# A gated cross-attention and routed low-rank kernel on eight cores: the order of its opening rewritten on every engine

## The chip, the cores and the metric

The kernel runs on the eight cores of one Trainium2 chip. Each core takes four of the 32 batches, and no core talks to another. A time is the device time of the slowest core in microseconds (us). A profile is of one execution; its span goes from the first to the last instruction of the slowest core.

The names of the engines: PE is TensorE's matmul side and PEld its weight loads, DVE is VectorE, ACT is ScalarE, POOL is GpSimd, SP is SyncE, which here only issues transfers.

## What is computed

```
x = x + tanh(g_xattn) * xattn(layernorm(x), ctx)     # x 32x64x512, ctx 32x64x128
x = x + tanh(g_ffn)   * ffn(layernorm(x))

xattn(u, c): q = Wq u ; k = Wk c ; v = Wv c           # 64x64 weights over the channels
             attention = softmax(q^T k / sqrt(64))    # 512 x 128 for a batch
             out = Wskip u + v attention^T
ffn(h):      scores = h Wr^T                          # 64 experts
             gates = softmax over the 16 largest scores, 0 elsewhere
             out = 2 * sum over experts of gate * B (A h)      # rank 16
```

All inputs and the output are float32.

## The kernel before

**Tiles.** Two batches of 64 channels fill the 128 partitions, so a core has two tiles of x, each 128x512 (tile 0 and tile 1). The weights Wq, Wk, Wv and Wskip are laid out as block diagonals of 128x128: `qk` holds two of them, `vs` holds Wv, Wskip and the two gate scalars.

**Opening.** Both products with Wq and Wk are folded into one matrix. PE makes M from `qk` (line 796), ACT copies it with the scale into `qk_bd` (line 382), PE multiplies it with the context (G, line 801), and ACT copies G into the block-diagonal `g_bd` (line 389). DVE takes the statistics of a tile of x in two halves (`statistics`, line 439), adds eps and aggregates (`mean`), POOL raises the variance to the power -1/2 (line 273), and DVE writes the normalised tile `xn` (`normalize`, line 450). The energies of a tile are four products E(t, q) of a chunk of 128 columns of `xn` with `g_bd` (`energies`, line 663). For each chunk DVE takes the maxima (`largest`), ACT the exponentials with their sums (`exps`, line 340, two activations), DVE the reciprocals (`reciprocals`), and POOL divides (`divide`, line 283). PE turns the probabilities (line 688), ACT or DVE copies them to SBUF, and PE multiplies them with the values (`attend`, line 700) into the bank that already holds the product with Wskip (`skip`, line 673). The values are V = Wv ctx (`value`, line 647), scaled on DVE by tanh(g) (line 590); Wskip is scaled by tanh(g) on POOL into `skip_w` (line 271).

**Then** the second layernorm, turning of x, the hidden products with A (lines 762 to 772), the choice of the 16 largest scores on DVE, the products with B (lines 640 to 642), and the stores. A and B are split into a high and a low part, a_hi and a_lo, on ACT and POOL; `low_a0` (line 299) is the first of these subtractions on POOL, `high_a0` the copy on ACT ahead of it.

**Order.** The program is written engine by engine, each in a fixed order with waits on semaphores; nothing is scheduled automatically. So a waiting instruction holds all that is behind it on its engine. On PE the order is: 24 dummy products (`keep_busy`, line 792, bf16 ones that nobody reads), M, 8 dummies, G for both tiles, V(0), E(0, 0..3), V(1), skip of tile 0, E(1, 0..3), then the turns. V(0) waits for `vs`. On POOL: constants, deviation of tile 0, then `skip_w` (waits for `vs` and for tanh), the deviation of tile 1, `low_a0(0)`, then the divisions. On DVE the statistics of tile 1 stand ahead of the first maxima, and `normalize(1)` stands after the second. On ACT tanh and `high_a0(0)` stand ahead of all the exponentials. ACT's first activation is the copy to `qk_bd`; the load of ACT's function table is put ahead of it.

**Transfers.** SP issues qk, the second half of x tile 0, vs, the halves of A's first group, Wr, the rest of A, and B. ACT issues the first half of x tile 0, ctx, and x tile 1 as one transfer of 256 KB.

Of the kernel before, what the change touches and what calls it, by code (L numbers as in the profile page):

```python
# [20 lines left out]
def build_program(batches, C, N, M, K, RANK):  # L21
# [26 lines left out]
    def sb(name, shape, dt=F32):  # L48
        return stack.enter_context(nc.sbuf_tensor(name, shape, dt))
# [4 lines left out]
    def sem(name):  # L54
        return stack.enter_context(nc.semaphore(name))

    def sems(name, count=TILES):
        return [sem(f"{name}{n}") for n in range(count)]
# [14 lines left out]
    b_lo = sb("b_lo", [P, KR_CHUNKS, N], F32R)  # L73
    ident = sb("ident", [P, P])
    tanh_g = sb("tanh_g", [P, 2])
    qk_bd = sb("qk_bd", [P, P])


# [81 lines left out]


    x0_in = sems("x0_in", 2)
    x1_in = sem("x1_in")
    ctx_in = sem("ctx_in")
    qk_in = sem("qk_in")
    vs_in = sem("vs_in")
# [64 lines left out]
    with stack, nc.Block() as block:  # L231

        @block.sync
        def _(sp):
            sp.dma_start(qk[:], qk_d).then_inc(qk_in, 16)
            sp.dma_start(x[0][:, N // 2:N], x_d[0, :, N // 2:N]).then_inc(x0_in[1], 16)
            sp.dma_start(vs[:], vs_d).then_inc(vs_in, 16)
            for s in range(2):
                chunks = slice(s * HALVES, (s + 1) * HALVES)
                sp.dma_start(a_raw[:, 0, chunks], a_d[0, :, chunks]).then_inc(a0_in[s], 16)  # L240
            sp.dma_start(wr_raw[:], wr_d).then_inc(wr_in, 16)
            for g in range(1, GROUPS):
                sp.dma_start(a_raw[:, g], a_d[g]).then_inc(a_in[g], 16)
            for g in range(GROUPS):
                sp.dma_start(b_raw[:, 2 * g:2 * g + 2], b_d[g]).then_inc(b_in[g], 16)

            for t in range(TILES):
                for n in range(2):
                    cols = slice(n * N // 2, (n + 1) * N // 2)
                    sp.wait_ge(result_made[t], n + 1)  # L250
                    sp.dma_start(out_d[t, :, cols], result[t][:, cols]).then_inc(stored, 16)
            sp.wait_ge(stored, 16 * 2 * TILES)

        @block.gpsimd
        def _(pool):
# [7 lines left out]
            pool.wait_ge(constants_made, 4)  # L263
            nc.gpsimd.tensor_tensor(fold[:], ident[:, 0:K], ident[:, K:2 * K], ALU.add).then_inc(constants_made, 1)

            for t in range(TILES):
                if t == 1:

                    pool.wait_ge(vs_in, 16)
                    pool.wait_ge(tanh_made, 1)  # L270
                    nc.gpsimd.tensor_scalar(skip_w[:], ws_bd, tanh_g[:, 0:1], None, ALU.mult).then_inc(skip_w_made, 1)
                pool.wait_ge(ln1_step[t], 4)
                nc.gpsimd.tensor_tensor(rstd[t][:], mean_var[t][:, 1:2], minus_half[:], ALU.pow).then_inc(rstd_made[t], 1)

            def deviation_x1(t):
                pool.wait_ge(squared[t], 1)
# [4 lines left out]
            def divide(t, q):  # L281
                pool.wait_ge(rec_made[t], q + 1)
                nc.gpsimd.tensor_tensor(prob_n[t][:, q], prob[t][:, q], prob_rec[t][:, q].unsqueeze(2).to_broadcast([P, 2, M]),  # L283
                                        ALU.mult).then_inc(norm_made[t], 1)
# [11 lines left out]
            def low_a0(s):  # L296
                chunks = slice(s * HALVES, (s + 1) * HALVES)
                pool.wait_ge(a0_hi_made, s + 1)
                nc.gpsimd.tensor_tensor(a_lo[:, 0, chunks], a_raw[:, 0, chunks], a_hi[:, 0, chunks].bitcast(F32), ALU.subtract).then_inc(a_lo_made, 1)

            low_a0(0)
            for t in range(TILES):
                for q in range(CHUNKS if t < TILES - 1 else CHUNKS - 1):
                    divide(t, q)
            pool.wait_ge(wr_hi_made, 1)
            nc.gpsimd.tensor_tensor(wr_hl[:, :, 1], wr_raw[:], wr_hl[:, :, 0].bitcast(F32), ALU.subtract).then_inc(wr_lo_made, 1)
            low_a0(1)
# [8 lines left out]
        def _(act):  # L316
            act.dma_start(x[0][:, 0:N // 2], x_d[0, :, 0:N // 2]).then_inc(x0_in[0], 16)
            act.dma_start(ctx[:], ctx_d).then_inc(ctx_in, 16)
            act.dma_start(x[1][:, 0:N], x_d[1]).then_inc(x1_in, 16)

            def split_a(g):
                act.wait_ge(a_in[g], 16)
# [2 lines left out]
            def high_a0(s):  # L325

                chunks = slice(s * HALVES, (s + 1) * HALVES)
                act.wait_ge(a0_in[s], 16)
                nc.scalar.activation(a_hi[:, 0, chunks], a_raw[:, 0, chunks], ACT.Copy).then_inc(a0_hi_made, 1)
# [6 lines left out]
            def exps(t, q):  # L336

                act.wait_ge(max_made[t], q + 1)
                for b in range(2):
                    w = nc.scalar.activation(prob[t][:, q, b, :], ps_e[t][q][:, b * M:(b + 1) * M], ACT.Exp,  # L340
                                             bias=minus_max[t][:, q, b:b + 1], accum_out=prob_sum[t][:, q, b:b + 1])
                w.then_inc(exp_made[t], 1)
# [42 lines left out]
            for t in range(TILES):  # L385
                act.wait_ge(g_made[t], 1)
                for b in range(2):
                    own = slice(b * C, (b + 1) * C)
                    w = nc.scalar.activation(g_bd[own, t, b, :], ps_g[t][own, 0:M], ACT.Copy)
                w.then_inc(g_copied[t], 1)  # L390
            act.wait_ge(vs_in, 16)
            nc.scalar.activation(tanh_g[:], g_both, ACT.Tanh).then_inc(tanh_made, 1)
            high_a0(0)
            for t in range(TILES):
                for q in range(CHUNKS):
                    exps(t, q)
            act.wait_ge(wr_in, 16)
            nc.scalar.activation(wr_hl[:, :, 0], wr_raw[:], ACT.Copy).then_inc(wr_hi_made, 1)
            high_a0(1)
            copy_pt(1, 0)  # L400
            copy_pt(1, 1)
            copy_pt(1, 2)
# [26 lines left out]
        def _(dve):  # L429
            nc.vector.memset(g_bd[:], 0.0).then_inc(zeroed, 1)  # L430

            def statistics(t):

                for s in range(2):
                    if t == 0:
                        dve.wait_ge(x0_in[s], 16)
                    elif s == 0:
                        dve.wait_ge(x1_in, 16)
                    nc.vector.bn_stats(stats[t][:, s, :], x[t][:, s * N // 2:(s + 1) * N // 2]).then_inc(ln1_step[t], 1)  # L439

            def mean(t):
# [135 lines left out]
            mean(0)  # L577
            normalize(0, slice(0, P))
            normalize(0, slice(P, N))
            statistics(1)  # L580
            mean(1)
            largest(0, 0)
            largest(0, 1)
            normalize(1)
            largest(0, 2)
            reciprocals(0, 0)
            largest(0, 3)
            dve.wait_ge(v_made, 1)
            dve.wait_ge(tanh_made, 1)
            nc.vector.tensor_scalar(v[:].rearrange("p t c -> p (t c)"), ps_v[:, 0:TILES * P], tanh_g[:, 0:1], None, ALU.mult).then_inc(v_copied, 1)  # L590
            reciprocals(0, 1)
            largest(1, 0)
            reciprocals(0, 2)
            largest(1, 1)
            reciprocals(0, 3)
            largest(1, 2)
            reciprocals(1, 0)
            largest(1, 3)
# [38 lines left out]
        def _(pe):  # L637
# [153 lines left out]
                for _ in range(count):  # L791
                    nc.tensor.matmul(unused[:, 0:P], ones, ones, start=True, stop=True)  # L792

            keep_busy(24, bank[7])
            pe.wait_ge(qk_in, 16)
            nc.tensor.matmul(ps_m[:, 0:P], wk_bd, wq_bd, start=True, stop=True).then_inc(m_made, 1)
            keep_busy(8, bank[7])
# [1 line left out]
            pe.wait_ge(ctx_in, 16)  # L799
            for t in range(TILES):  # L800
                nc.tensor.matmul(ps_g[t][:, 0:M], qk_bd[:], ctx[:, t, :], start=True, stop=True).then_inc(g_made[t], 1)
            value(0)
            for q in range(CHUNKS):
                energies(0, q)
            value(1)
            skip(0, 0)
            skip(0, 1)
# [92 lines left out]
```

## Time and profile before

| | us |
|---|---|
| three runs of the kernel | 60.74, 61.33, 62.0 (median 61.33) |
| span of the profiled execution, slowest core (core 1) | 59.3 |
| spans of the eight cores in it | 56.9 to 59.3 |
| PE busy on core 1 | 46.7 (79%) |
| DVE, ACT, POOL busy on core 1 | 34.4, 25.8, 24.5 |

The page gives the span of the profiled execution and no time of its own beside it; a run's time also holds what lies ahead of the first and behind the last instruction. The median of the runs is 2.0 us above this span. How to read the page: an engine's busy share is a mean over stages, and PE, the busiest, is idle in four places: in the opening, twice in the middle (near 32 to 35 us and 42 to 44 us), and at the end. The chain that ended last goes through PE for 59% of the span and through one transfer, that of `vs`, for 12%.

### The profile page before, as it was taken

How to read it: one execution, taken by the hardware profiler on the slowest of the kernel's cores; microseconds unless marked ns; L12 is line 12 of the kernel's file. 1: busy time of each engine (PE TensorE's matmuls, PEld its weight loads, DVE VectorE, ACT ScalarE, POOL GpSimd, SP SyncE). 2: the span in 40 equal slices, each digit the busy share in tenths (PEclk: the TensorE clock that was granted, in tenths of full speed). 3: DMA queues.
4: the chain of work that ended last, by engine and by line, in shares of the span. 5: the costliest groups of instructions: out<-in, count | busy, mean ns of one | idle time of the engine just before them, and what ended most of it. 6: DMA issues, size and time to landing. Idle time of an engine off the chain costs nothing.

```text
span 59.3 us, 1136 instructions; the slowest of 8 cores (56.9 to 59.3 us)
## 1 busy us (share of the span) xinstructions
PE 46.7 (79%) x323; PEld 41.5 (70%) x323; DVE 34.4 (58%) x86; ACT 25.8 (44%) x71; POOL 24.5 (41%) x31
## 2 busy tenths in 40 slices
PE   2965407999999999999999039999039999999920
PEld 2944307878865657799997029999049999999910
DVE  1107405496479368813999999999998600502020
ACT  0007461689199788998499007950006100000000
POOL 3400304654497960069999910799900000000000
PEclk9999955556999999999999975599997569999998
DMA  0399689999899610000000000000000000050202
GB/s 0 74 281 119 160 263 342 323 348 332 265 362 346 268 66 11 0 0 0 0 0 0 0 0 11 0 0 6 0 0 0 0 0 0 0 177 11 88 0 88
DMA packets 2886, 5.84 MB, mean 99 GB/s; under 512 B 320, under 2 KB 1600, under 8 KB 2880
## 3 DMA queue, kind: packets, MB, share of 16 engines
q1 hardware_dynamic: 2448, 5.24, 28.5%
q10 hardware_dynamic: 432, 0.52, 3.4%
q8 instruction: 3, 0.05, 0.3%
q14 instruction: 3, 0.02, 0.1%
HBM read 5.24 MB, written 0.52 MB: 97 GB/s over the span
## 4 chain that ended last, share of the span: by engine, by line
PE 59%; issue 12%; DMA 12%; DVE 10%; SPq 1%; DVEq 0%
DMA vs_sb<-vs 12%; PE bank L663 9%; PE bank L640 7%; PE bank L641 7%; PE bank L642 7%; DVE hgt_lo L562 5%; PE bank L767 4%; PE bank L700 4%; PE bank L688 4%; PE bank L673 4%; PE bank L714 2%; PE bank L772 2%; PE bank L762 2%; PE bank L647 2%; PE bank L732 2%
## 5 line engine op out<-in xcount | busy, mean ns | idle before, releaser
L640 PE MATMUL bank<-b_hi,hgt_hi 128*128 128x256 f32 x32 | 9.7, 303 | 2.3 <-DVE hgt_lo L562 2.3
L641 PE MATMUL bank<-b_lo,hgt_hi 128*128 128x256 f32 x32 | 9.6, 301 | 0.0
L642 PE MATMUL bank<-b_hi,hgt_lo 128*128 128x256 f32 x32 | 9.5, 298 | 0.0
L640 PEld LDWEIGHTS bank<-b_hi,hgt_hi 128*128 128x128 f32 x32 | 6.7, 210 | 2.5 <-issue 2.5
L289 POOL TENSOR_TENSOR a_lo<-a_raw,a_hi 128x1024 fp32r<-128x1024 f32 x3 | 7.1, 2383 | 0.0
L294 POOL TENSOR_TENSOR b_lo<-b_raw,b_hi 128x1024 fp32r<-128x1024 f32 x2 | 5.6, 2810 | 3.2 <-ACT b_hi L334 3.1
L642 PEld LDWEIGHTS bank<-b_hi,hgt_lo 128*128 128x128 f32 x32 | 6.8, 212 | 0.0
L641 PEld LDWEIGHTS bank<-b_lo,hgt_hi 128*128 128x128 f32 x32 | 6.8, 212 | 0.0
L573 DVE TENSOR_TENSOR result<-bank,signed_x 128x256 f32<-128x256 f32 x4 | 1.6, 424 | 8.6 <-PE bank L642 8.6
L340 ACT ACTIVATE prob<-bank,minus_max 128x128 f32<-128x128 f32 x16 | 5.7, 370 | 1.9 <-DVE minus_max L454 1.9
L663 PE MATMUL bank<-g_bd,xn 128*128 128x256 f32 x16 | 5.5, 506 | 0.0
L767 PE MATMUL bank<-xft_lo,a_hi 128*128 128x256 f32 x32 | 5.3, 318 | 0.0
L283 POOL TENSOR_TENSOR prob_n<-prob,prob_rec 128x256 f32<-128x256 f32 x7 | 4.2, 612 | 2.8 <-DVE prob_rec L466 2.8
L772 PE MATMUL bank<-xft_hi,a_lo 128*128 128x256 f32 x32 | 4.9, 300 | 0.0
L379 ACT ACTIVATE hgt_hi<-hg 128x512 fp32r<-128x512 f32 x4 | 2.5, 632 | 5.6 <-DVE hg L556 5.6
L562 DVE TENSOR_TENSOR hgt_lo<-hg,hgt_hi 128x512 fp32r<-128x512 f32 x4 | 4.7, 1224 | 0.2 <-ACT hgt_hi L379 0.2
L767 PEld LDWEIGHTS bank<-xft_lo,a_hi 128*128 128x128 f32 x32 | 4.9, 225 | 0.0
L792 PE MATMUL bank<-const-bfloat16-1.0 128*128 128x128 bf16 x39 | 3.9, 275 | 1.1 <-PEq L32 1.1
L663 PEld LDWEIGHTS bank<-g_bd,xn 128*128 128x128 f32 x16 | 4.1, 263 | 0.7
L762 PE MATMUL bank<-xft_hi,a_hi 128*128 128x256 f32 x32 | 4.5, 284 | 0.1
L439 DVE BATCH_NORM_STATS2 stats<-x_sb 128x6 f32<-128x256 f32 x4 | 1.6, 423 | 5.1 <-DMA x_sb<-x 5.1
L772 PEld LDWEIGHTS bank<-xft_hi,a_lo 128*128 128x128 f32 x32 | 4.5, 212 | 0.0
(88 smaller groups left out, 90.7 us busy)
## 6 DMA issues: line engine op xcount, KB each, us to landing
b_raw<-b SPq DMA_DIRECT2D x4, 512.0 KB, 11.9
a_raw<-a SPq DMA_DIRECT2D x3, 512.0 KB, 9.4
a_raw<-a SPq DMA_DIRECT2D x2, 256.0 KB, 8.0
out<-result SPq DMA_DIRECT2D x4, 128.0 KB, 1.7
x_sb<-x ACTq DMA_DIRECT2D x1, 256.0 KB, 7.5
vs_sb<-vs SPq DMA_DIRECT2D x1, 129.0 KB, 7.1
x_sb<-x ACTq DMA_DIRECT2D x1, 128.0 KB, 3.3
qk_sb<-qk SPq DMA_DIRECT2D x1, 128.0 KB, 3.1
```

The source lines that it names most:

```text
L283: nc.gpsimd.tensor_tensor(prob_n[t][:, q], prob[t][:, q], prob_rec[t][:, q].unsqueeze(2).to_broadcast([P, 2, M]), ALU.mult).then_inc(norm_ ...
L289: nc.gpsimd.tensor_tensor(a_lo[:, g], a_raw[:, g], a_hi[:, g].bitcast(F32), ALU.subtract).then_inc(a_lo_made, 1)
L294: nc.gpsimd.tensor_tensor(b_lo[:, own], b_raw[:, own], b_hi[:, own].bitcast(F32), ALU.subtract).then_inc(last_b_lo_made, 1)
L340: w = nc.scalar.activation(prob[t][:, q, b, :], ps_e[t][q][:, b * M:(b + 1) * M], ACT.Exp, bias=minus_max[t][:, q, b:b + 1], accum_out=pro ...
L562: nc.vector.tensor_tensor(hgt_lo[:, own].rearrange("p j n -> p (j n)"), hg[:, g], hgt_hi[:, own].rearrange("p j n -> p (j n)").bitcast(F32 ...
L640: nc.tensor.matmul(dst, hi_l, hi_r, start=start, stop=False)
L641: nc.tensor.matmul(dst, hi_l, lo_r, start=False, stop=False)
L642: return nc.tensor.matmul(dst, lo_l, hi_r, start=False, stop=stop)
L663: nc.tensor.matmul(ps_e[t][q][:, 0:2 * M], xn[t][:, q * P:(q + 1) * P], g_bd[:, t].rearrange("p b m -> p (b m)"), start=True, stop=True).t ...
L762: nc.tensor.matmul(dst, a_hi[:, g, c, own], xft_hi[:, c], start=n == 0 and c == 0, stop=False)
L767: nc.tensor.matmul(dst, a_hi[:, g, c, own], xft_lo[:, c], start=False, stop=False)
L772: w = nc.tensor.matmul(dst, a_lo[:, g, c, own], xft_hi[:, c], start=False, stop=n == 1 and c == CHUNKS - 1)
```

## The change

On PE four more dummies stand at the start, fourteen new ones behind G, and V(0) moves behind the four energies of tile 0, next to V(1). On ACT an exponential of one constant column follows the issues of the transfers; tanh moves behind the exponentials of two chunks, and both `high_a0` stand between the exponentials of tile 0 and those of tile 1. On POOL, `skip_w` moves behind the first division, the deviation of tile 1 behind the second, and `low_a0(0)` behind the fourth. On DVE all four maxima of tile 0 and one reciprocal come ahead of the statistics of tile 1, and `normalize(1)` comes after the scaling of V. x tile 1 is two transfers of 128 KB, the first half third on ACT's queue, the second half third on SP's, ahead of `vs`; each half has its semaphore.

```diff
--- before.py
+++ after.py
@@ -73,6 +73,7 @@
     b_lo = sb("b_lo", [P, KR_CHUNKS, N], F32R)
     ident = sb("ident", [P, P])
     tanh_g = sb("tanh_g", [P, 2])
+    table_warm = sb("table_warm", [P, 1])
     qk_bd = sb("qk_bd", [P, P])
 
 
@@ -160,7 +161,7 @@
 
 
     x0_in = sems("x0_in", 2)
-    x1_in = sem("x1_in")
+    x1_in = sems("x1_in", 2)
     ctx_in = sem("ctx_in")
     qk_in = sem("qk_in")
     vs_in = sem("vs_in")
@@ -234,6 +235,7 @@
         def _(sp):
             sp.dma_start(qk[:], qk_d).then_inc(qk_in, 16)
             sp.dma_start(x[0][:, N // 2:N], x_d[0, :, N // 2:N]).then_inc(x0_in[1], 16)
+            sp.dma_start(x[1][:, N // 2:N], x_d[1, :, N // 2:N]).then_inc(x1_in[1], 16)
             sp.dma_start(vs[:], vs_d).then_inc(vs_in, 16)
             for s in range(2):
                 chunks = slice(s * HALVES, (s + 1) * HALVES)
@@ -263,14 +265,14 @@
             pool.wait_ge(constants_made, 4)
             nc.gpsimd.tensor_tensor(fold[:], ident[:, 0:K], ident[:, K:2 * K], ALU.add).then_inc(constants_made, 1)
 
-            for t in range(TILES):
-                if t == 1:
-
-                    pool.wait_ge(vs_in, 16)
-                    pool.wait_ge(tanh_made, 1)
-                    nc.gpsimd.tensor_scalar(skip_w[:], ws_bd, tanh_g[:, 0:1], None, ALU.mult).then_inc(skip_w_made, 1)
+            def deviation_x(t):
                 pool.wait_ge(ln1_step[t], 4)
                 nc.gpsimd.tensor_tensor(rstd[t][:], mean_var[t][:, 1:2], minus_half[:], ALU.pow).then_inc(rstd_made[t], 1)
+
+            def scale_skip():
+                pool.wait_ge(vs_in, 16)
+                pool.wait_ge(tanh_made, 1)
+                nc.gpsimd.tensor_scalar(skip_w[:], ws_bd, tanh_g[:, 0:1], None, ALU.mult).then_inc(skip_w_made, 1)
 
             def deviation_x1(t):
                 pool.wait_ge(squared[t], 1)
@@ -298,10 +300,16 @@
                 pool.wait_ge(a0_hi_made, s + 1)
                 nc.gpsimd.tensor_tensor(a_lo[:, 0, chunks], a_raw[:, 0, chunks], a_hi[:, 0, chunks].bitcast(F32), ALU.subtract).then_inc(a_lo_made, 1)
 
+            deviation_x(0)
+            divide(0, 0)
+            scale_skip()
+            divide(0, 1)
+            deviation_x(1)
+            divide(0, 2)
+            divide(0, 3)
             low_a0(0)
-            for t in range(TILES):
-                for q in range(CHUNKS if t < TILES - 1 else CHUNKS - 1):
-                    divide(t, q)
+            for q in range(CHUNKS - 1):
+                divide(1, q)
             pool.wait_ge(wr_hi_made, 1)
             nc.gpsimd.tensor_tensor(wr_hl[:, :, 1], wr_raw[:], wr_hl[:, :, 0].bitcast(F32), ALU.subtract).then_inc(wr_lo_made, 1)
             low_a0(1)
@@ -316,7 +324,8 @@
         def _(act):
             act.dma_start(x[0][:, 0:N // 2], x_d[0, :, 0:N // 2]).then_inc(x0_in[0], 16)
             act.dma_start(ctx[:], ctx_d).then_inc(ctx_in, 16)
-            act.dma_start(x[1][:, 0:N], x_d[1]).then_inc(x1_in, 16)
+            act.dma_start(x[1][:, 0:N // 2], x_d[1, :, 0:N // 2]).then_inc(x1_in[0], 16)
+            nc.scalar.activation(table_warm[:], nc.const_aps.tensor(0.0, (P, 1), F32), ACT.Exp)
 
             def split_a(g):
                 act.wait_ge(a_in[g], 16)
@@ -388,15 +397,18 @@
                     own = slice(b * C, (b + 1) * C)
                     w = nc.scalar.activation(g_bd[own, t, b, :], ps_g[t][own, 0:M], ACT.Copy)
                 w.then_inc(g_copied[t], 1)
+            exps(0, 0)
+            exps(0, 1)
             act.wait_ge(vs_in, 16)
             nc.scalar.activation(tanh_g[:], g_both, ACT.Tanh).then_inc(tanh_made, 1)
+            exps(0, 2)
+            exps(0, 3)
             high_a0(0)
-            for t in range(TILES):
-                for q in range(CHUNKS):
-                    exps(t, q)
+            high_a0(1)
+            for q in range(CHUNKS):
+                exps(1, q)
             act.wait_ge(wr_in, 16)
             nc.scalar.activation(wr_hl[:, :, 0], wr_raw[:], ACT.Copy).then_inc(wr_hi_made, 1)
-            high_a0(1)
             copy_pt(1, 0)
             copy_pt(1, 1)
             copy_pt(1, 2)
@@ -432,10 +444,7 @@
             def statistics(t):
 
                 for s in range(2):
-                    if t == 0:
-                        dve.wait_ge(x0_in[s], 16)
-                    elif s == 0:
-                        dve.wait_ge(x1_in, 16)
+                    dve.wait_ge((x0_in if t == 0 else x1_in)[s], 16)
                     nc.vector.bn_stats(stats[t][:, s, :], x[t][:, s * N // 2:(s + 1) * N // 2]).then_inc(ln1_step[t], 1)
 
             def mean(t):
@@ -577,22 +586,22 @@
             mean(0)
             normalize(0, slice(0, P))
             normalize(0, slice(P, N))
-            statistics(1)
-            mean(1)
             largest(0, 0)
             largest(0, 1)
-            normalize(1)
             largest(0, 2)
+            largest(0, 3)
             reciprocals(0, 0)
-            largest(0, 3)
+            statistics(1)
+            reciprocals(0, 1)
+            mean(1)
             dve.wait_ge(v_made, 1)
             dve.wait_ge(tanh_made, 1)
             nc.vector.tensor_scalar(v[:].rearrange("p t c -> p (t c)"), ps_v[:, 0:TILES * P], tanh_g[:, 0:1], None, ALU.mult).then_inc(v_copied, 1)
-            reciprocals(0, 1)
+            reciprocals(0, 2)
+            normalize(1)
+            reciprocals(0, 3)
             largest(1, 0)
-            reciprocals(0, 2)
             largest(1, 1)
-            reciprocals(0, 3)
             largest(1, 2)
             reciprocals(1, 0)
             largest(1, 3)
@@ -791,7 +800,7 @@
                 for _ in range(count):
                     nc.tensor.matmul(unused[:, 0:P], ones, ones, start=True, stop=True)
 
-            keep_busy(24, bank[7])
+            keep_busy(28, bank[7])
             pe.wait_ge(qk_in, 16)
             nc.tensor.matmul(ps_m[:, 0:P], wk_bd, wq_bd, start=True, stop=True).then_inc(m_made, 1)
             keep_busy(8, bank[7])
@@ -799,9 +808,10 @@
             pe.wait_ge(ctx_in, 16)
             for t in range(TILES):
                 nc.tensor.matmul(ps_g[t][:, 0:M], qk_bd[:], ctx[:, t, :], start=True, stop=True).then_inc(g_made[t], 1)
-            value(0)
+            keep_busy(14, bank[7])
             for q in range(CHUNKS):
                 energies(0, q)
+            value(0)
             value(1)
             skip(0, 0)
             skip(0, 1)
```

## Rows read from the trace of the kernel before

**Rows 1.** The page: the chain that ended last, share of the span by line.

```profile
DMA vs_sb<-vs 12%; PE bank L663 9%; PE bank L640 7%; PE bank L641 7%; PE bank L642 7%; DVE hgt_lo L562 5%; PE bank L767 4%; PE bank L700 4%; PE bank L688 4%; PE bank L673 4%; PE bank L714 2%; PE bank L772 2%; PE bank L762 2%; PE bank L647 2%; PE bank L732 2%
```

**Rows 2.** Spans and mean granted TensorE clock of cores 1, 3 and 6.

```profile
core 1: 59.3 us, clock 0.881
...
core 3: 58.0 us, clock 0.971
...
core 6: 57.5 us, clock 0.911
```

**Rows 3.** Chain that ended last, core 1: start us, us, what.

```profile
1.97 7.14 DMA vs_sb<-vs
```

**Rows 4.** Timeline of PE, core 1: start, us, engine, line, operation, count, idle before.

```profile
1.10 2.72 PE L792 MATMUL bank<-const-bfloat16-1.0 128*128 128x128 bf16 x24 [1.10 <-PEq L32]
...
4.63 0.63 PE L792 MATMUL bank<-const-bfloat16-1.0 128*128 128x128 bf16 x8
6.71 0.68 PE L801 MATMUL bank<-ctx_sb,qk_bd 128*128 128x128 f32 x4 [1.45 <-ACT qk_bd L382]
9.24 0.77 PE L647 MATMUL bank<-vs_sb,ctx_sb 128*128 128x128 f32 x2 [1.85 <-DMA vs_sb<-vs]
9.80 3.62 PE L663 MATMUL bank<-g_bd,xn 128*128 128x256 f32 x8
...
14.88 1.89 PE L663 MATMUL bank<-g_bd,xn 128*128 128x256 f32 x8
```

**Rows 5.** Timeline of ACT and its queue, core 1.

```profile
1.49 0.46 ACTq L318 DMA_DIRECT2D ctx_sb<-ctx  x1
...
4.88 1.28 ACT L382 ACT_TABLE_LOAD   x1 [4.88 <-PE bank L796]
6.18 0.28 ACT L382 ACTIVATE qk_bd<-bank 128x128 f32<-128x128 f32 x1
7.27 1.14 ACT L389 ACTIVATE g_bd<-bank 64x128 f32<-64x128 f32 x4 [0.81 <-PE bank L801]
```

**Rows 6.** Timeline of DVE, core 1.

```profile
6.76 0.74 DVE L450 TENSOR_SCALAR xn<-x_sb,mean_var,rstd 128x128 f32<-128x128 f32 x2 [0.80 <-POOL rstd L273]
9.55 0.75 DVE L439 BATCH_NORM_STATS2 stats<-x_sb 128x6 f32<-128x256 f32 x2 [2.06 <-DMA x_sb<-x]
...
12.16 0.74 DVE L450 TENSOR_SCALAR xn<-x_sb,mean_var,rstd 128x512 f32<-128x512 f32 x1
...
13.16 0.15 DVE L466 RECIPROCAL prob_rec<-prob_sum 128x2 f32<-128x2 f32 x1
...
15.58 0.42 DVE L454 TENSOR_REDUCE minus_max<-bank 128x2 f32<-128x256 f32 x1 [1.00 <-PE bank L663]
```

**Rows 7.** Timeline of POOL, core 1.

```profile
9.58 0.62 POOL L271 TENSOR_SCALAR skip_w<-vs_sb,tanh_g 128x128 f32<-128x128 f32 x1 [2.93 <-ACT tanh_g L392]
10.82 0.57 POOL L273 TENSOR_TENSOR rstd<-mean_var,minus_half 128x1 f32<-128x1 f32 x1 [0.61 <-DVE mean_var L446]
11.36 1.26 POOL L299 TENSOR_TENSOR a_lo<-a_raw,a_hi 128x512 fp32r<-128x512 f32 x1
13.45 0.61 POOL L283 TENSOR_TENSOR prob_n<-prob,prob_rec 128x256 f32<-128x256 f32 x1 [0.83 <-DVE prob_rec L466]
```

**Rows 8.** Transfers of core 1: issue, count, KB, us from issue to landing.

```profile
ctx_sb<-ctx ACTq DMA_DIRECT2D x1, 128.0 KB, 3.8
```

**Rows 9.** Timeline of DVE, core 3.

```profile
7.91 0.74 DVE L450 TENSOR_SCALAR xn<-x_sb,mean_var,rstd 128x128 f32<-128x128 f32 x2 [0.80 <-POOL rstd L273]
```

**Rows 10.** Timeline of PE, core 3.

```profile
13.46 1.89 PE L663 MATMUL bank<-g_bd,xn 128*128 128x256 f32 x8
```

**Rows 11.** Timeline of PE, core 6.

```profile
14.79 1.89 PE L663 MATMUL bank<-g_bd,xn 128*128 128x256 f32 x8
```

**Rows 12.** Stretch of core 1: busy us (count) by engine, clock, DMA share, GB/s.

```profile
45.30:48.70 3.40, 3.40 (x19) 3.40 (x18) 1.43 (x3) 0.87 (x2) 0.00 (x0) 0.53 0.00 0
```

**Rows 13.** The same stretch of core 6.

```profile
45.30:48.70 3.40, 3.40 (x32) 3.40 (x32) 1.32 (x3) 0.75 (x2) 0.00 (x0) 1.00 0.00 0
```

## The prediction

> **What bounds the kernel now.** I read the page's chain that ended last, then the spans by core, then the timelines of the opening. The page gives the largest share of the chain outside PE's products to one transfer, that of `vs` [rows 1]: it is issued at 1.97 and lands 7.14 later, at 9.11 us [rows 3]. The reader is to see in PE's timeline what hangs on it: PE has finished G at 7.39, sits idle for 1.85 us, and only then does V(0), behind which E(0) stands, although `vs` has nothing to do with the energies [rows 4]. The second thing is the clock. E(0) takes 3.62 us and E(1), the same four products, 1.89 [rows 4]: the first runs at the lower of the two clock levels, 1.2 GHz, after a PE that had done little since the eight dummies, the second at 2.4 GHz. From the start of E(1) on core 1, at 14.88, to the end of its span of 59.3 are 44.4 us [rows 2, 4]; I call this the rest. On core 6 the rest is 57.5 - 14.79 = 42.7 [rows 2, 11]. The two rests differ by what one stretch shows: from 45.3 to 48.7 core 1 starts 19 matmuls at a mean clock of 0.53 and core 6 starts 32 at 1.00 [rows 12, 13]. So a span is the start of E(1) plus a rest that a fall of the clock lengthens by some 1.7 us, and the slowest core is the one with bad luck in both.
>
> **What moves the start of E(0).** The table load, 1.28 us, lies on ACT between M and `qk_bd` [rows 5]. After the change it runs behind the issues on ACT, which are over by 2.5, and M comes at 4.8. `qk_bd` then runs from 4.88 to 5.16 instead of 6.18 to 6.46. G needs ctx as well, which lands at 1.49 + 3.8 = 5.29 [rows 5, 8]; with the lag of 0.25 that G shows behind `qk_bd` [rows 4, 5] it starts at about 5.4 and ends at 6.1. `g_bd` follows at the old lag of 0.56 (6.71 to 7.27), at 6.0 to 7.1, its first half at 6.5 [rows 4, 5]. E(0, 0) needs the first part of `xn`, the first of two instructions that take 0.74 together from 6.76: done at about 7.1 [rows 6]. The fourteen dummies, at 0.63 / 8 = 0.08 each, end at 7.2 [rows 4]. E(0) starts at S = 7.15 instead of 9.80, 2.65 earlier; all but 0.3 of the table load is hidden by `xn`. The four dummies more at the start cost 4 x 2.72 / 24 = 0.45 at most and end at 4.27, before M at 4.3: nothing; where `qk` lands sooner they may cost up to 0.4, behind which `xn` still covers.
>
> **What moves the start of E(1).** The gain is not the 2.65, since the chain to `xn` of tile 1 now starts only when DVE is done with tile 0's maxima. With PE at 2.4 GHz, from S: the first maximum 0.70 later (14.88 to 15.58), each next one 1.89 / 4 = 0.47 later, and 0.42 for the fourth: 2.53 [rows 4, 6]. The reciprocal starts there, and the first division 0.29 later (13.16 to 13.45), at 2.82 [rows 6, 7]. On POOL stand then divide 0.61, `skip_w` 0.62, divide 0.61, deviation 0.57: 5.23 [rows 7]. DVE's own leg is shorter: 2.53 + 0.15 + (10.82 - 9.55 = 1.27, statistics to the start of the deviation) + 0.15 for a reciprocal between them = 4.10, against 4.66 at which POOL is ready for the deviation [rows 6, 7]. So POOL's two divisions and `skip_w` are what is late next. Then `normalize(1)`. It took 0.74 before, beside `low_a0` on POOL: this ran from 11.36 to 12.62 and `xn` ended at 12.90, 0.28 behind it [rows 6, 7]. After the change POOL goes from the deviation straight to the third division, 0.61, so I take 0.61 + 0.28 = 0.89; without the collision it would be near 0.4. Sum 6.12; E(1) starts at S + 6.15 = 13.3, against 14.88: **1.6 us earlier on core 1**.
>
> The same sum on core 3: `xn` of tile 0 starts at 7.91 there, because its x lands late [rows 9], so S = 8.3 and E(1) at 14.45, against 13.46 before [rows 10]. That core **loses 1.0 us** and its 58.0 becomes 59.0 [rows 2]. Before, it had the time, since `xn` of tile 1 was made while PE was still in E(0); now the late tile 0 and the serial chain add up. Which core is slowest after the change is then open: in this execution 59.3 on core 1 becomes 57.7, and core 3 would have 59.0. Which core gets late data and which a bad rest changes from run to run; I take the slowest core's E(1) at 14.1, between 13.3 and 14.45 and nearer to the upper, since the slowest of eight counts: a gain of 0.8.
>
> **Transfers.** `vs` gets the half tile of 128 KB ahead of it on SP and loses as much as competes with it on ACT's queue: between 0 later (the same bytes in all) and 1.0 later (7.14 / 7 for one of the seven transfers of this size that are in by then [rows 3]). It is needed by `skip_w`, which starts 0.47 behind the landing (9.11 to 9.58 [rows 3, 7]) and which POOL reaches at S + 3.43 = 10.6. So `vs` may land until 10.1, and both ends cost nothing on core 1. x tile 1 is needed at S + 2.53 = 9.7 and was there at 9.55 [rows 6]; the halves come no later in sum. The Trainium skill, DMA: Bandwidth & Descriptors, section Issuing engines are not separate DMA queues, says that transfers of different issuers run on the same sixteen engines and interleave, and that a second issuer saves issue time alone. By that rule the split in two queues brings nothing and the order does: x ahead of `vs`, and `vs` at the later end. The sum stays as it is by either. `high_a0(0)` and `(1)` on ACT, and `low_a0(0)` on POOL (1.26 [rows 7]), come into the wait for E(1)'s maxima, which begin at S + 6.85; POOL is through at S + 7.8 at worst and the first division of tile 1 comes at about S + 8.3. Nothing. V(0) and V(1) fall into the gap that PE has anyway. If that cover is gone (`vs` later than 10.1), each us counts fully.
>
> **The rest** keeps its order from E(1) on; I let it stand, with at most 0.2 won because divisions of tile 0 no longer wait for reciprocals behind tile 1's first maximum.
>
> The sum is -0.8 us against the span of 59.3. Runs lie 2.0 above the span at the median, 61.33, and I take that distance as kept: **60.5 us**.
>
> **The rivals.**
> 1. *The full gain.* No core has late data or the collision costs less: 1.3 to 2.0 off, 59.3 to 60.0. For it: core 1's own sum, and a clock that no longer falls in the opening. Against: eight cores, of which one like core 3 is enough. 0.25.
> 2. *The clock falls ahead of E(1).* PE has V and skip, some 1.8 us of work, between S + 1.9 and S + 6.15; the trace shows that after the dummies, with G alone in a gap of 4 us, E(0) ran at the lower level. Then E(1) costs 3.62 - 1.89 = 1.73 more [rows 4], about the 1.7 of a slow stretch. On a core with the full gain that is 59.4, on a late one 60.7 of span: time 60.9 to 61.9. Beside it stands the Trainium skill, TensorE: Matmul & The Clock Gate, Part 1: the throttled state is the default and activity releases it. 0.20 together with the case that all cores' gain is eaten by the serial chain alone.
> 3. *Slower: `vs` becomes the bound.* If its landing slips past 10.1, tanh, `skip_w`, a division, the deviation and `xn` all follow: 0.47 + 0.62 + 0.61 + 0.57 + 0.1 + 0.89 = 3.3 behind it [rows 6, 7]. To be 1.2 us slower E(1) would start at 16.1, so `vs` would land at 12.8, 3.7 later than now. For it: the transfer is already 7 us under way. Against: 128 KB more ahead of it are worth 1.0. By itself it would give 62.6 and more; with a fallen clock behind it 1.7 of delay is enough. 0.06.
> 4. *It does not do what it says.* The load for the exponential leaves out a function used later, and a second load of 1.28 [rows 5] stands before tanh: `skip_w` would start 1.28 later at most, and the gain shrinks to nothing, 61.0 to 61.8. Before, one load served all. 0.03.
>
> **How the numbers follow.** The forecast, 60.1 to 60.9, has 0.46. No change to tell from noise is within 2%, that is 60.1 to 62.56. Faster by more than 2%: rival 1 (0.25) and a tenth at the lower edge of the forecast, 0.35. Slower: rival 3, and a bit of rival 2, 0.06. The rest, 0.59, is within 2%. The range of 59.5 to 61.5 leaves out the upper half of rival 1's gain and the far side of rivals 2 to 4.
>
> **What would show it.** In the profile after: the table load near 2.5 and `qk_bd` by 5.2 (right) or near 6.2 (wrong); E(0) at 7.1 with about 1.9 for its eight rows, not 3.6; E(1) at 13.3 on a core with early data and 14.4 on a late one; `normalize(1)` longer than 0.6 beside a division; the deviation of tile 1 waiting for POOL's divisions and not for DVE; `vs` landing between 9.1 and 10.1; a granted clock of 1.00 from 7 to 15. The forecast is wrong if the chain to `xn` of tile 1 does not run through POOL, if E(1) runs at the lower clock, or if the rest changes by more than 0.5.

## The result and the profile after

The changed kernel takes 61.58 us (median of 20 runs, 61.23 to 62.96) against 61.03 for the kernel before (20 runs beside them, 60.01 to 62.02). The ratio is 1.0165, interval 1.0127 to 1.0204: slower by 1.3 to 2.0%. The forecast was 60.5, range 59.5 to 61.5, so the time lies just outside and the sign is the other one. Ratios here and below leave out runs in which one die was disturbed or which lay over 1.5% above their kernel's fastest, so they rest on fewer runs than the medians and can order the kernels differently, and where too few runs were left there is none.

The page of the changed kernel, with the granted clock by slices of 1.5 us and the chain that ended last:

```profile
span 59.7 us, 1175 instructions; the slowest of 8 cores (57.3 to 59.7 us)
...
PEclk9999999995589999999999999999975599999999
...
PE bank L801 9%; PE bank L649 8%; PE bank L650 7%; PE bank L651 7%; PE bank L672 7%; PE bank L776 5%; DVE hgt_lo L571 5%; PE bank L709 4%; PE bank L771 4%; PE bank L697 3%; PE bank L781 3%; PE bank L723 2%; DVE minus_max L463 2%; PE bank L741 2%; PE bank L810 1%
```

Line 801 is now `keep_busy`; `vs`, the largest transfer of the chain before [rows 1], is gone from it. The clock has its lower level in two places, slices 10 to 12 and again from 44 us. Spans and mean clock by core:

```profile
core 0: 57.3 us, clock 0.970
core 1: 59.4 us, clock 0.943
...
core 4: 59.7 us, clock 0.943
...
core 6: 57.9 us, clock 0.971
```

Cores 1 and 4 are two us longer than core 0, at a lower mean clock. PE's timeline of core 4, in the columns of [rows 4], shows where:

```profile
1.10 3.15 PE L801 MATMUL bank<-const-bfloat16-1.0 128*128 128x128 bf16 x28 [1.10 <-PEq L32]
4.28 0.77 PE L805 MATMUL bank<-qk_sb 128*128 128x128 f32 x2
4.83 1.06 PE L801 MATMUL bank<-const-bfloat16-1.0 128*128 128x128 bf16 x8
5.69 1.08 PE L810 MATMUL bank<-ctx_sb,qk_bd 128*128 128x128 f32 x4
6.61 0.98 PE L801 MATMUL bank<-const-bfloat16-1.0 128*128 128x128 bf16 x14
7.43 1.94 PE L672 MATMUL bank<-g_bd,xn 128*128 128x256 f32 x8
9.21 0.61 PE L656 MATMUL bank<-vs_sb,ctx_sb 128*128 128x128 f32 x4
11.48 1.10 PE L682 MATMUL bank<-xn,skip_w 128*128 128x256 f32 x4 [1.67 <-POOL skip_w L275]
13.46 3.60 PE L672 MATMUL bank<-g_bd,xn 128*128 128x256 f32 x8 [0.88 <-DVE xn L459]
16.89 0.60 PE L697 MATMUL bank<-ident,prob_n 128*128 128x128 f32 x4
```

and the same product on core 0:

```profile
12.82 1.97 PE L672 MATMUL bank<-g_bd,xn 128*128 128x256 f32 x8 [0.87 <-DVE xn L459]
```

E(0) starts at 7.43 instead of 9.80 and takes 1.94 instead of 3.62 [rows 4]: the opening does what it should. Then PE idles 1.67 us for `skip_w` and 0.88 for `xn`, and E(1) takes 3.60 on core 4 against 1.97 on core 0. Busy time by stretch on core 4 (columns as in [rows 12]) shows the clock beside it:

```profile
9.00:11.00 2.00, 0.81 (x6) 0.60 (x4) 1.88 (x9) 2.00 (x14) 0.88 (x2) 1.00 1.04 385
11.00:13.30 2.30, 1.10 (x4) 0.68 (x4) 1.31 (x5) 1.74 (x7) 2.03 (x4) 1.00 1.05 294
13.30:16.80 3.50, 3.34 (x8) 2.74 (x9) 1.27 (x5) 1.48 (x8) 1.83 (x2) 0.51 0.98 330
```

From 9.0 to 13.3 PE is busy for 1.91 us of 4.3, at a clock of 1.00, and in the stretch of E(1) the clock is 0.51: 1.2 GHz. E(1) ends at 17.06; on core 1 before it ended at 16.77 [rows 4]. From there to the end are 42.6 us after and 42.5 before (59.7 - 17.06, 59.3 - 16.77). Core 1 after shows the same as core 4: E(1) from 13.42 takes 3.57. On the other six cores it takes 1.97. The whole gain of 2.4 us at the start of E(0) is gone at the end of E(1), and 0.3 more.

ACT and POOL on core 4, for the steps of the prediction:

```profile
2.46 1.28 ACT L328 ACT_TABLE_LOAD   x1 [2.46 <-issue]
...
5.14 0.28 ACT L391 ACTIVATE qk_bd<-bank 128x128 f32<-128x128 f32 x1 [1.19 <-PE bank L805]
6.54 1.14 ACT L398 ACTIVATE g_bd<-bank 64x128 f32<-64x128 f32 x4 [1.12 <-PE bank L810]
```

```profile
10.12 0.61 POOL L285 TENSOR_TENSOR prob_n<-prob,prob_rec 128x256 f32<-128x256 f32 x1 [3.49 <-DVE prob_rec L475]
10.71 0.62 POOL L275 TENSOR_SCALAR skip_w<-vs_sb,tanh_g 128x128 f32<-128x128 f32 x1
11.30 0.61 POOL L285 TENSOR_TENSOR prob_n<-prob,prob_rec 128x256 f32<-128x256 f32 x1
11.88 0.57 POOL L270 TENSOR_TENSOR rstd<-mean_var,minus_half 128x1 f32<-128x1 f32 x1
12.42 0.61 POOL L285 TENSOR_TENSOR prob_n<-prob,prob_rec 128x256 f32<-128x256 f32 x1
```

DVE's normalisation of tile 1, and the transfer of `vs`:

```profile
12.56 0.76 DVE L459 TENSOR_SCALAR xn<-x_sb,mean_var,rstd 128x512 f32<-128x512 f32 x1 [0.99 <-POOL rstd L270]
```

```profile
vs_sb<-vs SPq DMA_DIRECT2D x1, 129.0 KB, 6.0
```

Core 6 is the late core of this execution. Its G, the fourteen dummies, E(0) and E(1):

```profile
6.44 1.18 PE L810 MATMUL bank<-ctx_sb,qk_bd 128*128 128x128 f32 x4
7.42 1.70 PE L801 MATMUL bank<-const-bfloat16-1.0 128*128 128x128 bf16 x14
8.91 2.00 PE L672 MATMUL bank<-g_bd,xn 128*128 128x256 f32 x8
...
14.99 1.97 PE L672 MATMUL bank<-g_bd,xn 128*128 128x256 f32 x8 [0.87 <-DVE xn L459]
```

### The profile page after: what moved, and what is told of

The parts are those of the page before. It is cut to its first block, busy times and chain, and to the rows that moved or that the text cites. A ratio compares the mean times of both kernels' runs of the same rounds, so it can differ in the third digit from the quotient of the medians.

```text
span 59.7 us, 1175 instructions; the slowest of 8 cores (57.3 to 59.7 us)
## 1 busy us (share of the span) xinstructions
PE 47.2 (79%) x341; PEld 42.1 (71%) x341; DVE 34.5 (58%) x86; ACT 25.9 (43%) x72; POOL 24.6 (41%) x31
## 3 DMA queue, kind: packets, MB, share of 16 engines
q1 hardware_dynamic: 2592, 5.38, 30.0%
## 4 chain that ended last, share of the span: by engine, by line
PE 66%; DVE 15%; issue 12%; POOL 2%; DVEq 1%; POOLq 0%
PE bank L801 9%; PE bank L649 8%; PE bank L650 7%; PE bank L651 7%; PE bank L672 7%; PE bank L776 5%; DVE hgt_lo L571 5%; PE bank L709 4%; PE bank L771 4%; PE bank L697 3%; PE bank L781 3%; PE bank L723 2%; DVE minus_max L463 2%; PE bank L741 2%; PE bank L810 1%
## 5 line engine op out<-in xcount | busy, mean ns | idle before, releaser
L801 PE MATMUL bank<-const-bfloat16-1.0 128*128 128x128 bf16 x57 | 5.8, 279 | 1.1 <-PEq L32 1.1
L801 PEld LDWEIGHTS bank<-const-bfloat16-1.0 128*128 128x128 bf16 x57 | 5.3, 131 | 1.2 <-issue 1.1
L463 DVE TENSOR_REDUCE minus_max<-bank 128x2 f32<-128x256 f32 x8 | 3.4, 425 | 3.2 <-PE bank L672 3.2
L776 PE MATMUL bank<-xft_lo,a_hi 128*128 128x256 f32 x32 | 4.5, 284 | 0.0
L577 DVE TENSOR_TENSOR b_lo<-b_raw,b_hi 128x1024 fp32r<-128x1024 f32 x2 | 4.5, 2252 | 0.0
```

What stands on the lines that cost most here:

```text
L776: nc.tensor.matmul(dst, a_hi[:, g, c, own], xft_lo[:, c], start=False, stop=False)
```

## The experiments

Every kernel was timed beside the kernel before (median 61.06 for the first four, 61.12 for the last four). "S" is the start of E(0), as in the prediction.

| kernel | median us | ratio to before, interval |
|---|---|---|
| changed | 61.58 | 1.0165 (1.0127 to 1.0204) |
| changed, both gaps filled | 59.94 | 0.985 (0.976 to 0.994) |
| changed, deviation first on POOL | 60.58 | 0.994 (0.989 to 0.999) |
| before, early table load alone | 61.08 | 1.003 (0.998 to 1.008) |
| before, PE's order alone | 61.31 | none |
| filled, and deviation first | 60.31 | 0.981 (0.972 to 0.991) |
| changed, first gap filled | 60.70 | 0.982 (0.974 to 0.990) |
| filled, table load back in place | 63.66 | none |
| filled, x tile 1 whole | 60.58 | 0.991 (0.987 to 0.996) |

**1. Both gaps filled.** The theory is that PE's idle time ahead of E(1) lets the clock fall.

```diff
             value(1)
+            keep_busy(24, bank[7])
             skip(0, 0)
             skip(0, 1)
+            keep_busy(14, bank[3])
             for q in range(CHUNKS):
                 energies(1, q)
```

> The changed kernel with 24 more dummy products between V(1) and skip of tile 0, and 14 between that skip and E(1), so that PE has work where it stood idle for 1.67 and 0.88 us. Theory 1 (the clock falls in these gaps and E(1) runs at the lower level on some core in each run): E(1) takes about 1.95 us on every core, never 3.6, no core shows a fall of the clock between 9 and 17 us, and the slowest core loses the 1.7 us: time near 60.0, 0.97 to 0.98 of the changed kernel and up to 0.99 of the kernel before. Theory 2 (the serial chain to xn of tile 1 and the core with late data set the time): E(1) takes 1.95, but the slowest core is a late one with E(1) near 15.0 and a span of 59.5 to 60: time 61.3 to 61.6, as the changed kernel. Theory 3 (what stands behind E(1) became longer, by a fall of the clock near 42 us instead of 35): the time stays at 61.3 to 61.6 with all E(1) starts at or below 13.5.

Measured: 59.94 us, ratio 0.985 to before. The stretches of core 4, the same as shown for the changed kernel:

```profile
9.00:11.00 2.00, 2.00 (x26) 1.91 (x26) 1.99 (x8) 2.00 (x12) 0.61 (x2) 1.00 1.00 356
11.00:13.30 2.30, 2.04 (x24) 1.70 (x22) 1.21 (x5) 2.00 (x8) 2.29 (x4) 1.00 1.06 326
13.30:16.80 3.50, 3.44 (x24) 2.88 (x22) 2.41 (x8) 1.78 (x11) 2.40 (x3) 1.00 0.97 310
```

```profile
13.73 1.97 PE L672 MATMUL bank<-g_bd,xn 128*128 128x256 f32 x8
```

PE is busy for 4.04 of the 4.3 us, 2.13 more than in the changed kernel, with products that nobody reads; the clock stays at 1.00, and E(1) takes 1.97. On all eight cores it took 1.94 to 1.97, and none had a fall between 9 and 17 us. E(1) starts no sooner (12.92 to 14.05, each core 6.03 to 6.16 behind its S). One profile with no fall on eight cores, against two on eight, would be thin by itself; but in the profiles of all five kernels below in which the first gap is filled (experiments 1 and 5 to 8) not one of 40 cores has a fall there, and in those of the three kernels that reach E(1) through unfilled gaps (changed, experiments 2 and 4) six of 24 have one. The first theory holds. The second and third, with 61.3 to 61.6, fall as the main cause.

How much of the gain is the clock of E(1) alone is less certain. The slowest spans of the two profiles differ by 2.0 us (59.7 and 57.7), and E(1) by 1.6. But the part from the start of E(1) to the end changed on other cores as well: of the six cores of the changed kernel on which E(1) took 1.97, five have 44.5 to 44.6 us and one 42.9; in the filled kernel six of eight have 42.9 to 43.1. No run shows why the later falls of the clock lie differently. And the filled kernel has one run of six at 61.51, in which a core with a mean clock of 0.972 sets a span of 59.9: that is a late core, as in the second theory, and the dummies do not help it.

**2. The deviation of tile 1 first on POOL.**

```diff
             deviation_x(0)
-            divide(0, 0)
             scale_skip()
-            divide(0, 1)
             deviation_x(1)
+            divide(0, 0)
+            divide(0, 1)
```

> The changed kernel with POOL's order of skip_w and the deviation of tile 1 put ahead of the two divisions (DVE as changed). skip_w then waits for tanh, and the deviation comes 1.2 us sooner. Theory 1 (clock): the gap on PE ahead of E(1) is about 1.0 us shorter, falls become rarer but not gone; E(1) starts near S + 5.2 instead of S + 6.05; time 60.3 to 61.0. Theory 2 (serial chain): the whole 0.9 us comes off on every core, late ones too: 60.7. Theory 3 (the part behind E(1)): no change beyond 0.3, 61.3 to 61.6.

Measured: 60.58, ratio 0.994. E(1) starts at S + 5.35 to S + 5.38 instead of S + 6.05 on all eight cores. On core 4 PE still waits for `skip_w` and for `xn`:

```profile
11.37 1.10 PE L682 MATMUL bank<-xn,skip_w 128*128 128x256 f32 x4 [1.43 <-POOL skip_w L275]
12.90 3.65 PE L672 MATMUL bank<-g_bd,xn 128*128 128x256 f32 x8 [0.43 <-DVE xn L459]
```

The gaps are 1.43 and 0.43 us, and E(1) takes 3.65. It was the only one of eight cores with a fall there (the changed kernel had two), and it sets the span, 59.0. Shorter gaps do not end the fall; whether they make it rarer, as the clock theory said, one core against two does not show. The second theory's 60.7 is as near, so this run alone does not tell the two apart; the first does.

**3. The table load alone, in the kernel before.**

```diff
             act.dma_start(x[1][:, 0:N], x_d[1]).then_inc(x1_in, 16)
+            nc.scalar.activation(table_warm[:], nc.const_aps.tensor(0.0, (P, 1), F32), ACT.Exp)
```

> The kernel before with only the early load of ACT's table. It frees qk_bd 1.3 us earlier, but V(0) still waits for vs at 9.1 and holds E(0). All theories: E(0) starts as before, 9.6 to 9.8; ratio to before 1.00, within 0.5%. If G earlier makes the idle time of PE ahead of V(0) longer, the clock falls as before in the opening and nothing else changes.

Measured: 61.08, ratio 1.003. PE of core 4:

```profile
9.07 0.77 PE L649 MATMUL bank<-vs_sb,ctx_sb 128*128 128x128 f32 x2 [2.88 <-DMA vs_sb<-vs]
9.63 3.62 PE L665 MATMUL bank<-g_bd,xn 128*128 128x256 f32 x8
```

V(0) waits 2.88 us for `vs` and E(0) stands behind it, at the lower clock. On the eight cores E(0) started at 8.2 to 10.6, against 8.5 to 10.0 before. Freed time ahead of a wait for a transfer was worth nothing here, as expected.

**4. PE's order alone, in the kernel before.**

```diff
-            keep_busy(24, bank[7])
+            keep_busy(28, bank[7])
...
-            value(0)
+            keep_busy(14, bank[7])
             for q in range(CHUNKS):
                 energies(0, q)
+            value(0)
             value(1)
```

> The kernel before with only PE's part: 28 dummies, 14 behind G, V(0) behind E(0). The table load stays between M and qk_bd, so E(0) starts near 8.4 instead of 7.4, and DVE and POOL keep their order: statistics of tile 1 ahead of the first maxima, skip_w and the deviation of tile 1 ahead of the divisions. Theory 1 (clock): E(0) runs at the higher level or partly so, E(1) comes near 12.9 to 13.3, with a gap on PE of 1 us or so ahead of it; faster than before by 1 to 2%. Theory 2 (the serial chain through DVE and POOL is what cost the gain): since that chain is not in this kernel, it is faster than before by 1 to 2% too, on late cores as well. Theory 3 (a start of E(1) at 13 puts PE's idle time near 42 us where the clock falls): as slow as the changed kernel, 61.3 to 61.6.

Measured: 61.31, with no ratio. PE of core 4:

```profile
10.22 1.03 PE L673 MATMUL bank<-xn,skip_w 128*128 128x256 f32 x4
13.82 3.19 PE L663 MATMUL bank<-g_bd,xn 128*128 128x256 f32 x8 [2.57 <-DVE xn L450]
```

Here too a gap on PE, 2.57 us, stands ahead of E(1), which then runs at the lower clock for most of its length (3.19 us). Cores 1 and 5 show the same, with gaps of 2.34 and 2.32; cores 0 and 6, with gaps of 1.10 and 0.58, run E(1) at full clock, and on cores 2 and 7 it is E(0) that runs at the lower one. My expectation of 1 to 2% missed: I had put the gap at one us on every core. DVE of core 4 shows why it is longer:

```profile
10.33 0.75 DVE L439 BATCH_NORM_STATS2 stats<-x_sb 128x6 f32<-128x256 f32 x2 [3.15 <-DMA x_sb<-x]
...
12.27 1.40 DVE L450 TENSOR_SCALAR xn<-x_sb,mean_var,rstd 128x512 f32<-128x512 f32 x1 [0.18 <-POOL rstd L273]
```

x of tile 1 comes only at 10.3, and the normalisation, beside `low_a0` on POOL (12.13 to 13.39), takes 1.40 where I had 0.74. The serial chain of the changed DVE and POOL orders is not in this kernel, and it is no faster than before, so that chain is not needed for the loss. The gap is in its place, but here it comes with a late E(1), and this run does not separate the two.

**5. Filled, and the deviation first.** The edit is the sum of 1 and 2, with 20 and 10 dummies.

> The changed kernel with dummies in PE's gaps (20 behind V(1), 10 behind skip of tile 0) and with skip_w and the deviation of tile 1 ahead of the two divisions. The clock theory, in its form after the first four runs: the two causes are separate and add. Filling took the fall ahead of E(1) away (59.94), the order on POOL moves E(1) from S + 6.05 to S + 5.37, so E(1) starts at 12.2 to 13.3, always at the higher level: 59.2 to 59.5, ratio to before 0.970 to 0.978. Rival: once the clock does not fall, the slowest core is set by the falls near 35 and 42 us alone, and an earlier E(1) brings nothing: 59.9, as with the dummies alone.

Measured: 60.31, ratio 0.981 (0.972 to 0.991), against 0.985 (0.976 to 0.994) with the dummies alone. E(1) starts at 12.2 to 13.3 in the profile, takes 1.94 to 1.97 everywhere, and comes 0.7 us sooner behind S than in experiment 1 on seven of eight cores. The time does not show it: the two intervals nearly coincide, and the median of 60.31 lies above both expectations. In the profile five cores of eight have 44.6 to 44.8 from the start of E(1) to the end, three of them with falls near both 33 and 43 us, and the slowest, cores 2 and 5 at 57.8, are among the five. The rival is the better reading for this execution, that the later falls then set the slowest core, but no run took them away. In the three runs above 60.5 it is something else: the slowest core has a span of 58.9 to 59.7 at a mean clock of 0.971, so it had one fall only and must have been late.

**6. Only the first gap filled.** The 24 dummies of experiment 1 without the 14.

> The changed kernel with the 24 dummies behind V(1) only; the gap of 0.88 us between skip of tile 0 and E(1) stays empty. If it is PE's idle time summed over a stretch that lets the clock fall, the longer gap is the one that matters and no core shows a fall ahead of E(1): 59.9 to 60.1, as with both gaps filled. Rival: the last gap alone is enough for a fall on some core: E(1) of 3.6 us somewhere, 60.6 to 61.5.

Measured: 60.70, ratio 0.982. Three of the six runs were at 59.76 to 59.98, as with both gaps filled. E(1) took 1.97 on all eight profiled cores, six of them with the gap of 0.87 us still ahead of it: filling the longer gap is enough. Whether filling the shorter one alone would be, no run shows. The median lies in the rival's range and not for the rival's reason: in two of the other three runs (61.42 and 61.50) a core with a mean clock of 0.971 to 0.972 sets the span. The profile is of the first of them. Its slowest core, core 1, has E(0) at 8.76 and E(1) at 15.40 with a full clock there; M waited for `qk` until 4.74, and PE's fourteen dummies took 1.70 and E(0) 2.55, so this core was late because its clock was still low. The third, 61.93, has 0.943 on its slowest core and no profile.

**7. Filled, with the table load back between M and `qk_bd`.**

```diff
-            nc.scalar.activation(table_warm[:], nc.const_aps.tensor(0.0, (P, 1), F32), ACT.Exp)
```

> The changed kernel with both gaps filled, and without the early load of ACT's table: the load returns between M and qk_bd. With the clock held, the load moves g_bd from 6.5 to 7.8 and E(0) behind it: where xn of tile 0 is ready at 7.1 the start S goes to about 7.8 to 8.0, and E(1) follows 0.7 to 1.0 later: 60.6 to 60.9. Rival: on the slowest core xn of tile 0 is late by itself and hides the load: 59.9 to 60.1.

Measured: 63.66, the largest difference of all, and outside both expectations. PE and the span of the slowest core, core 6:

```profile
7.09 1.20 PE L809 MATMUL bank<-ctx_sb,qk_bd 128*128 128x128 f32 x4 [1.06 <-ACT qk_bd L390]
8.08 1.70 PE L800 MATMUL bank<-const-bfloat16-1.0 128*128 128x128 bf16 x14
9.57 3.73 PE L671 MATMUL bank<-g_bd,xn 128*128 128x256 f32 x8
```

```profile
core 6: 62.0 us, clock 0.945
```

G waits 1.06 us for `qk_bd`, which comes 1.3 later because of the load, and on this core PE is still at the lower clock: the 14 dummies take 1.70 instead of 0.98 and E(0) 3.73 instead of 1.96. In the new order everything up to E(1) hangs on the end of E(0), so E(1) starts at 17.39, 7.8 behind S and not 6.05. On core 3 the dummies take 1.70 too, and E(0) 2.37. The seven cores other than core 6 have E(0) at 8.0 to 9.2 and E(1) at 14.1 to 15.6, about the 0.7 to 1.0 later that I expected. One bad core of eight is enough: in five of six runs the slowest core had a span of 61.7 to 62.3. So the early load is worth nothing in the old order (experiment 3) and in the new one, with its gaps filled, 3.7 us by the medians (63.66 - 59.94) and 2.0 in the one run without such a core (61.90). In the profile most of it goes through the clock on one core; that the other runs have the same cause is read from their spans alone.

**8. Filled, with x tile 1 whole on ACT's queue**, and `vs` third on SP's (the lines of the diff for `x1_in` undone).

> The changed kernel with both gaps filled, and x tile 1 as before: one transfer of 256 KB on ACT's queue, so vs is third on SP's. My sum says that x tile 1 is needed at S + 2.5 = 9.7 and lands at 9.5 when it comes whole: 59.9 to 60.1 on most cores, E(1) at S + 6.05. Rival: x lands after 10 on some cores (it took up to 8.2 us from its issue at 1.98 on core 5 before), DVE waits for it ahead of the reciprocals, and E(1) comes up to 0.5 later there: 60.1 to 60.4.

Measured: 60.58, ratio 0.991, against 0.985. DVE of core 4:

```profile
11.22 0.75 DVE L450 BATCH_NORM_STATS2 stats<-x_sb 128x6 f32<-128x256 f32 x2 [0.87 <-DMA x_sb<-x]
```

The reciprocal ahead of it ends at 10.35, and DVE then waits 0.87 us for x, until 11.2: E(1) starts at S + 6.55 there. Core 6 has S + 6.7. The rival holds in its mechanism, on two cores of eight, and the median is above its 60.1 to 60.4. The change of the transfers is worth half a us on such cores; in the time it does not show, as the intervals of the two ratios overlap. The Trainium skill, DMA: Bandwidth & Descriptors, section Issuing engines are not separate DMA queues, says that transfers of different issuers interleave on the same sixteen engines; by that the gain would come from the order (x ahead of `vs`) and not from the second queue. This run undoes both at once and does not tell which.

## Why the prediction was wrong

**Right, in the opening's steps.** The table load ran at 2.46, and `qk_bd` at 5.14 to 5.42 instead of 6.18 to 6.46, against 4.88 to 5.16 forecast: M on core 4 ran at the lower clock (0.77 us against 0.46 on core 1 before), which the sum had not. The eight dummies and G took longer too (1.06 and 1.08 against 0.63 and 0.68), and E(0) started at 7.43 straight behind the fourteen dummies. `xn` covered little of this: it began at 6.73, and on cores 2, 3, 5 and 7 E(0) starts 0.49 behind that. On six others E(0) started at 6.76 to 7.43, against 7.15 forecast; it took 1.94 to 2.00 us on all eight. The chain on DVE and POOL was right in its order and its size: divide, `skip_w`, divide and deviation follow each other on POOL without a pause from 10.12 to 12.45, the third division starts at 12.42 beside `normalize(1)`, and E(1) starts at S + 6.03 to S + 6.08 (6.15 forecast; 12.82 - 6.76 on core 0, 13.46 - 7.43 on core 4, 14.99 - 8.91 on core 6). `normalize(1)` took 0.76 from 12.56, where I had 0.89 from the end of the deviation on (12.45 to 13.32, 0.87).

**The step that failed** is "The rest keeps its order from E(1) on; I let it stand". On the slowest core the rest is not 44.4 but 46.2 us (59.7 - 13.46), and 1.71 of the 1.8 is E(1) itself, 3.60 against the 1.89 that the 44.4 contain [rows 4]. I had counted PE's gap ahead of E(1) as free time, and had the fall of the clock as a rival of 0.20, at 60.9 to 61.9; the measured 61.58 lies there. The rows told enough to weigh it higher. PE had stood still for most of 4 us ahead of V(0), and E(0) behind it ran at 1.2 GHz [rows 4]. The change moved this idle time behind E(0), it did not remove it: I had myself a work of 1.8 us in the 4.25 between S + 1.9 and S + 6.15. And I priced the fall for one core, where eight draw: in the 20 runs the slowest core had a mean clock that stands for two falls or more in 15, and in the other 5 it had one fall and a span of 59.9 to 60.1, which is what an E(1) near 15.5 gives with a rest of 44.5. Where the falls lay in runs without a profile is not known; that one of them was ahead of E(1) is taken over from the profiled run.

**Why it is slower and not equal.** Before, the lower clock hit E(0) on all eight profiled cores (3.02 to 3.62 us), while `xn` of tile 1, `skip_w` and the deviation were made beside it; E(1) took 1.89 to 1.97. Now E(0) is fast and its end starts a chain of 4 us in which PE has little to do, and the lower clock hits E(1), behind which everything waits. That E(1) ends 0.3 later on the slowest core is what the two profiles show; those two spans differ by 0.45 and the medians by 0.55. In the 5 runs whose slowest core had one fall (61.56 to 61.70) the loss fits what the prediction worked out for core 3: on a late core the serial chain comes on top. Those runs have no profile. How often each kernel draws which fall was not worked out further.

**The slowest core.** The forecast took a late core as the one that sets the time, with E(1) at 14.1. Core 6 is such a core, with E(1) at 14.99, and ended at 57.9, since its rest is 42.9. It was late for another reason than x: M waited for `qk` until 5.03, and behind it G took 1.18 us and the fourteen dummies 1.70, at the lower clock, while its `xn` began at 7.54 and E(0) only at 8.91. It was not the slowest in the profile; by the spans and clocks such a core was in 5 of 20 runs.

**Smaller terms.** `vs` was put at 0 to 1.0 later; on core 4 it is issued at about 2.4 and lands 6.0 later, at 8.4. On the eight cores it lands at 7.9 to 9.1, against 7.7 to 9.3 before, 0.3 earlier at the median. I had no ground to exclude an earlier landing, and the step cost nothing. The distance between a run and its slowest span was taken as 2.0 and is 1.6 to 1.7 (61.36 - 59.7 in the profiled run of the changed kernel); the median of before from 20 runs is 61.03 and not 61.33. Both together would have moved the forecast down, further from the result.

## What to carry to other kernels

Where PE's wait is taken away at one place, look for where its idle time comes back, and what runs first behind it: a fall of the clock costs most ahead of a product that everything else waits for. Here dummies in the gap ahead of such a product brought more than the reordering that shortened it (59.94 against 60.58), and the time is to be judged by the worst of all cores, not by the one in the profile. A serial chain across three engines is cheap to compute from the rows of before, to 0.1 us here where the data was in time; in experiment 4, where x came late and DVE met `low_a0` on POOL, my estimate of the gap ahead of E(1), one us, was 1.3 to 1.6 us short on three cores. The clock under it is not part of that sum and needs a term of its own.

## What the runs showed of the hardware

- The clock fell with no long pause on PE: gaps of 1.67 and 0.88 us, with 1.1 us of products between them, were enough on cores 1 and 4, and not on cores 3, 5, 6 and 7, which had the same gaps, nor on cores 0 and 2, with 1.34 and 1.29 in place of the first. With gaps of 1.43 and 0.43 one core of eight still fell; with the 0.87 alone, on six cores, none did. What decides which core falls stays open.
- Full work on PE does not bring the clock back at once: E(1) ran through its whole 3.60 us at about 0.50.
- The profile can show 1.00 while products take the time of the lower level: on core 3 of the kernel before it shows 1.00 for the whole opening, and E(0) took 3.60 us. So a mean clock of 0.97 does not exclude a slow opening.
- DVE's normalisation of 512 columns beside a division on POOL (12.42 to 13.03) ran from 12.56 to 13.32 and so ended 0.29 behind it; beside `low_a0` it was 0.28 [rows 6, 7]. The collision that the sum took from one row is the same for a shorter partner. In experiment 4 `low_a0` started at about the same time as the normalisation, which then took 1.40 us on cores 1, 4 and 5 and 1.63 on core 0, and again ended 0.28 to 0.29 behind POOL; on core 6, where it began 0.34 us ahead of `low_a0`, it took 0.55.

What stays open: whether the falls near 35 and 42 us, which make the part behind E(1) 43 or 44.5 us long, can be filled in the same way. It was not tried.
